# Block weights laid on diagonals by DMAs in pieces of 64 B instead of masked copies by VectorE and ScalarE

**Trace summary.** One profiled execution on the slowest core, in us unless ns is written; L12 is line 12 of the kernel. 1 busy time (PEld: TensorE's weight loads), 2 busy tenths in 40 slices (PEclk: granted clock), 3 DMA queues, 4 the chain that ended last, 5 costly groups with the idle time before them and its releaser, 6 DMA issues.

```text
span 156.0 us, 2682 instructions; the slowest of 8 cores (152.2 to 156.0 us)
## 1 busy us (share of the span) xinstructions
PE 130.8 (84%) x1054; PEld 129.4 (83%) x1054; DVE 130.8 (84%) x174; ACT 77.0 (49%) x126; POOL 84.6 (54%) x74
## 2 busy tenths in 40 slices
PE   6904996949931998945999999999999999999991
PEld 6904985939921997945999999999999999999991
DVE  2089999999999999999988778999998077777773
ACT  0049449742730358848029482667677795900000
POOL 8145994971998999999999999920000000000000
PEclk9995799995997599997799999999999999999999
DMA  2789999997555541402900000000000036777786
GB/s 60 135 308 307 312 321 335 345 251 233 202 168 206 210 170 51 129 2 88 315 0 4 0 0 0 4 0 0 0 4 0 0 137 273 296 299 294 305 328 230
DMA packets 8148, 24.66 MB, mean 158 GB/s; under 512 B 1072, under 2 KB 2096, under 8 KB 8136
## 3 DMA queue, kind: packets, MB, share of 16 engines
q1 hardware_dynamic: 8136, 24.50, 45.7%
HBM read 16.11 MB, written 8.39 MB: 157 GB/s over the span
## 4 chain that ended last, share of the span: by engine, by line
PE 52%; DVE 37%; DMA 4%; issue 4%; SPq 0%; DVEq 0%
PE PS L408 52%; DVE W L342 27%; DMA R<-in_row_right_dram 4%; DVE R L166 3%; DVE R L169 2%; DVE R L168 2%; DVE R L329 1%; DVE diag_dve L160 1%; SPq L197 0%; DVE X L374 0%; DVE Y L374 0%; DVE WI L363 0%; DVEq L140 0%
## 5 line engine op out<-in xcount | busy, mean ns | idle before, releaser
L408 PE MATMUL PS<-X,W 128*128 128x128 f32 x512 | 66.7, 294 | 20.5 <-issue 8.3
L408 PEld LDWEIGHTS PS<-X,W 128*128 128x128 f32 x512 | 65.5, 208 | 21.7 <-issue 16.4
L342 DVE TENSOR_SCALAR W<-R,mask 128x512 f32<-128x512 f32 (+1 forms) x75 | 59.3, 864 | 0.2
L408 PE MATMUL PS<-Y,W 128*128 128x128 f32 x512 | 57.8, 273 | 0.0
L408 PEld LDWEIGHTS PS<-Y,W 128*128 128x128 f32 x512 | 57.7, 188 | 0.0
L296 ACT ACTIVATE W<-R,mask 128x512 f32<-128x512 f32 (+1 forms) x61 | 36.2, 675 | 16.4 <-PE PS L408 11.4
L166 POOL TENSOR_TENSOR R<-L,R 128x512 f32<-128x512 f32 (+1 forms) x24 | 27.6, 1170 | 11.9 <-DMA R<-in_row_right_dram 5.0
L374 DVE TENSOR_TENSOR X<-PS,X 128x512 f32<-128x512 f32 x32 | 22.1, 692 | 11.3 <-PE PS L408 11.1
L290 ACT ACTIVATE Y<-PS 128x512 f32<-128x512 f32 x32 | 20.0, 637 | 21.3 <-PE PS L408 21.3
L290 ACT ACTIVATE X<-PS 128x512 f32<-128x512 f32 x32 | 19.7, 617 | 11.6 <-PE PS L408 11.6
L374 DVE TENSOR_TENSOR Y<-PS,Y 128x512 f32<-128x512 f32 x32 | 21.4, 699 | 3.5 <-PE PS L408 3.4
(11 more groups left out here) (13 smaller groups left out, 9.8 us busy)
## 6 DMA issues: line engine op xcount, KB each, us to landing
X<-in_x_dram SPq DMA_DIRECT2D x16, 512.0 KB, 16.8
out_dram<-X SPq DMA_DIRECT2D x13, 512.0 KB, 2.9
R<-in_col_right_dram SPq DMA_DIRECT2D x7, 512.0 KB
R<-in_row_right_dram SPq DMA_DIRECT2D x5, 512.0 KB
out_dram<-X SPq DMA_DIRECT2D x6, 256.0 KB, 2.4
R<-in_row_right_dram SPq DMA_DIRECT2D x2, 256.0 KB, 6.6
L<-in_col_left_dram SPq DMA_DIRECT2D x2, 192.0 KB, 15.1
L<-in_row_left_dram SPq DMA_DIRECT2D x1, 192.0 KB
```

What stands on the lines that cost most here:

```text
L342: nc.vector.tensor_scalar(W[:, batch % WEIGHT_SLOTS, first:first + count, p, :], R[:, batch % RIGHT_SLOTS, 0, first:first + count], mask[: ...
L408: last = nc.tensor.matmul(dst, W[:, batch % WEIGHT_SLOTS, within + v].rearrange("q p n -> q (p n)"), src, start=True, stop=True)
```

**Timings so far.**

| | before |
|---|---|
| time, median of 3 runs | 156.54 us (155.91 to 157.2) |
| span of the profiled execution, slowest core | 156.0 us |
| spans of the 8 cores | 152.2 to 156.0 us |
| TensorE busy | 130.8 us (84%) |
| VectorE busy | 130.8 us (84%) |
| ScalarE busy | 77.0 us (49%) |
| GpSimd busy | 84.6 us (54%) |
| DMA packets and bytes | 8,148, 24.66 MB |
| chain that ended last | TensorE matmuls 52%, VectorE 37%, DMA 4%, issue 4% |

**Task.**

```python
wI = w + eye(16)
ret = einsum('BGMTS,GMN->BGNTS', x, wI)
ret += einsum('BGITS,BTGIM->BGMTS', einsum('BGMTS,BTGIM->BGITS', x, qw1), qw2)   # row t, rank 2
ret += einsum('BGITS,BSGIM->BGMTS', einsum('BGMTS,BSGIM->BGITS', x, kw1), kw2)   # column s, rank 2
ret += x * qdd[t] + x * kdd[s]
```

**Modification.** W's three slots are zeroed once. Only the diagonal blocks are then written, by DMAs from SBUF to SBUF: for each batch eight DMAs, one for each group of 16 partitions, each of 16 x 32 pieces of 16 float32 (64 B). The zeros stay, since every batch writes the same places. Rows' blocks for both layers are made once, in RR, whose partitions hold 2 layers x 4 batches x 16 channels, in two halves, by VectorE. Columns' blocks are made in CR by GpSimd alone. X is loaded by DMAs that ScalarE issues. TensorE runs more matmuls on the identity before its first real one; their results are not used. The host prepares the row and column factors in the new order.

```diff
+        RR = sb("RR", [P, RANK, BATCH, CH])
+        RL = sb("RL", [P, FACTORS, BATCH])
+        RD = sb("RD", [P, HALF, CH])
+        CR = sb("CR", [P, BATCHES, RANK, BATCH, CH])
+        CL = sb("CL", [P, LAYERS, FACTORS, COLS])
+        CD = sb("CD", [P, COLS, CH])
...
+                def load_right_of_columns(layer, nth):
+                    if layer:
+
+                        slot, uses = (BATCHES + nth) % WEIGHT_SLOTS, (BATCHES + nth) // WEIGHT_SLOTS + 1
+                        sp.wait_ge(spread_done[slot], SPREAD * uses)
+                    sp.dma_start(CR[:, nth].rearrange("q i t n -> q (i t n)"),
+                                 col_right[layer, nth].unsqueeze(1).broadcast_to([GROUPS, CH, VALUES])
+                                 ).then_inc(col_right_loaded[nth], DMA)
+
+                def load_left_of_columns(layer):
+                    sp.dma_start(CL[:, layer].rearrange("q i s -> q (i s)"), col_left[layer]
+                                 ).then_inc(col_left_loaded[layer], DMA)
+
+                def wait_free(batch):
+                    if batch == 0:
+                        sp.wait_ge(zeroed_dve, 2)
+                    elif batch == 1:
+                        sp.wait_ge(zeroed_pool, 1)
+                    elif batch == 2:
+                        sp.wait_ge(zeroed_dve, 3)
+                    else:
+                        sp.wait_ge(full, BANKS_BATCH * (batch - WEIGHT_SLOTS + 1))
+
+                def spread(batch, first, end, signal):
                     step, nth = divmod(batch, BATCHES)
-                    signal = right_loaded[batch % RIGHT_SLOTS]
-                    if batch >= RIGHT_SLOTS:
-                        wait_spread(sp, batch - RIGHT_SLOTS)
-                    if batch in SHUFFLED:
-
-                        sp.wait_ge(right_zeroed, 1)
-                        src = (row_right[step // LAYERS, nth].unsqueeze(0).broadcast_to([GROUPS, VALUES])
-                               if step in (0, 3) else col_right[step // LAYERS, nth])
-                        sp.dma_start(R[0:P:CH, batch % RIGHT_SLOTS].rearrange("q i t n -> q (i t n)"), src
-                                     ).then_inc(signal, DMA)
-                        return
-                    src = (row_right[step // LAYERS, nth].unsqueeze(0).broadcast_to([P, VALUES]) if step in (0, 3) else
-                           col_right[step // LAYERS, nth].unsqueeze(1).broadcast_to([GROUPS, CH, VALUES]))
-                    sp.dma_start(R[:, batch % RIGHT_SLOTS].rearrange("q i t n -> q (i t n)"), src).then_inc(signal, DMA)
-
-                def load_first_right(first, count, signal):
-                    src = row_right[0, 0].rearrange("(i v) -> i v", i=RANK)[:, CH * first:CH * (first + count)]
-                    sp.dma_start(R[:, 0, :, first:first + count].rearrange("q i t n -> q i (t n)"),
-                                 src.unsqueeze(0).broadcast_to([P, RANK, CH * count])).then_inc(signal, DMA)
-
-                load_left(0, 0, 1, left_start)
-                load_first_right(0, START, right_start)
-                load_first_right(START, BATCH - START, right_loaded[0])
-                load_x(0)
-                load_left(0, 1, BATCHES, left_loaded[0])
-                load_right(2)
-                load_right(1)
-                load_x(1)
-                for batch in (4, 3):
-                    load_right(batch)
+                    for g in range(GROUPS):
+                        here = slice(CH * g, CH * (g + 1))
+                        if STEPS[step] in ("rows0", "rows1"):
+                            at = BATCHES * (step // LAYERS) + nth
+                            made = RR[CH * at:CH * (at + 1), 0, first:end]
+                        else:
+                            made = CR[here, nth, 0, first:end]
+                        sp.dma_start(W[here, batch % WEIGHT_SLOTS, first:end, g], made).then_inc(signal, DMA)
+
+                def spread_rows(batch):
+                    wait_free(batch)
+                    spread(batch, 0, BATCH, spread_done[batch % WEIGHT_SLOTS])
+
+                def spread_columns(batch):
+                    sp.wait_ge(columns_made, batch - BATCHES + 1)
+                    wait_free(batch)
+                    spread(batch, 0, BATCH, spread_done[batch % WEIGHT_SLOTS])

+                sp.dma_start(RL[:, :, :].rearrange("q i t -> q (i t)"), row_left).then_inc(row_left_loaded, DMA)
+                for h in range(HALVES):
+                    for i in range(RANK):
+                        sp.dma_start(RR[:, i, HALF * h:HALF * (h + 1)].rearrange("q t n -> q (t n)"),
+                                     row_right[h, i].unsqueeze(1).broadcast_to([LAYERS * BATCHES, CH, HALF * CH])
+                                     ).then_inc(row_right_loaded[h], DMA)
+                sp.wait_ge(rows_made, 1)
+                sp.wait_ge(zeroed_dve, 1)
+                spread(0, 0, HALF, first_spread)
+                sp.wait_ge(rows_made, 2)
+                sp.wait_ge(zeroed_dve, 2)
+                spread(0, HALF, BATCH, spread_done[0])
+                load_left_of_columns(0)
                 sp.dma_start(WI[:, :, :].rearrange("q l n -> q (l n)"),
                              w.unsqueeze(0).broadcast_to([GROUPS, CH, LAYERS * CH])).then_inc(w_loaded, DMA)
+                spread_rows(1)
+                load_right_of_columns(0, 0)
+                spread_rows(2)
+                load_right_of_columns(0, 1)
+                load_right_of_columns(0, 2)
+                spread_rows(3)
+                load_right_of_columns(0, 3)
+                load_left_of_columns(1)
+                for batch in range(BATCHES, 2 * BATCHES):
+                    spread_columns(batch)
+                    load_right_of_columns(1, batch - BATCHES)
+                for batch in range(2 * BATCHES, 3 * BATCHES):
+                    spread_columns(batch)
+                for batch in range(3 * BATCHES, ALL_BATCHES):
+                    spread_rows(batch)
...
+                nc.gpsimd.memset(W[:, 1].rearrange("q t g n -> q (t g n)"), 0.0).then_inc(zeroed_pool, 1)
+
+                pool.wait_ge(delta_ready, 1)
+                for layer in range(LAYERS):
+
+                    pool.wait_ge(col_left_loaded[layer], DMA)
+                    pool.wait_ge(w_loaded, DMA)
+                    if layer:
+                        pool.wait_ge(columns_made, BATCHES)
+                    else:
+                        chained(nc.gpsimd.tensor_tensor(WI[:, :, :], WI[:, :, :],
+                                                        delta[:, :].unsqueeze(1).broadcast_to([P, LAYERS, CH]),
+                                                        ALU.add))
+                    for n in range(CH):
+                        steps[0] += 1
+                        nc.gpsimd.tensor_scalar(CD[:, :, n], CL[:, layer, RANK], delta[:, n:n + 1],
+                                                WI[:, layer, n:n + 1], ALU.mult, ALU.add).then_inc(pool_step, 1)
+                    pool.wait_ge(pool_step, steps[0])
+                    for nth in range(BATCHES):
+                        pool.wait_ge(col_right_loaded[nth], DMA * (layer + 1))
+                        here = slice(BATCH * nth, BATCH * (nth + 1))
+                        left = CL[:, layer, 0:RANK, here].unsqueeze(3).broadcast_to([P, RANK, BATCH, CH])
+                        chained(nc.gpsimd.tensor_tensor(CR[:, nth], CR[:, nth], left, ALU.mult))
+                        chained(nc.gpsimd.tensor_tensor(CR[:, nth, 0], CR[:, nth, 0], CR[:, nth, 1], ALU.add))
+                        nc.gpsimd.tensor_tensor(CR[:, nth, 0], CR[:, nth, 0], CD[:, here], ALU.add
+                                                ).then_inc(columns_made, 1)
...
+                for j in range(CHUNKS):
+                    act.dma_start(X[:, CHUNK2 * j:CHUNK2 * (j + 1)].rearrange("q a s c -> q (a s c)"), x[j]
+                                  ).then_inc(x_loaded[j], DMA)
...
-                def spread(batch, share, first=0, count=BATCH):
-                    wait_made(act, (batch, first, count))
-                    wait_slot(act, batch)
-                    for p in range(GROUPS - share, GROUPS):
-                        nc.scalar.activation(W[:, batch % WEIGHT_SLOTS, first:first + count, p, :],
-                                             R[:, batch % RIGHT_SLOTS, 0, first:first + count], ACT.Copy,
-                                             scale=mask[:, p:p + 1]).then_inc(act_spread, 1)
-
...
-                def spread(batch, share, first=0, count=BATCH):
-                    wait_made(dve, (batch, first, count))
-                    wait_slot(dve, batch)
-                    for p in range(share):
-                        nc.vector.tensor_scalar(W[:, batch % WEIGHT_SLOTS, first:first + count, p, :],
-                                                R[:, batch % RIGHT_SLOTS, 0, first:first + count], mask[:, p:p + 1],
-                                                None, ALU.mult).then_inc(dve_spread, 1)
-
```

(172 more changed lines are left out.)

36 lines of the change are left out of this document (2 added, 34 removed).

**Estimate beforehand.** The prediction took TensorE's matmuls as the bound: about 10 us to first blocks, 7 us for half a batch, 118 us of matmuls and 3 us of last addition and store make 138 us; sharing with X makes 148 us, range 137 to 180.

**Outcome.** The kernel now needs 27.2% more time.

The kernel became slower: 199.5 us (median of 4 runs, 198.68 to 200.99) against 156.87 us before on the same chip, a ratio of 1.2725 with a 95% interval of 1.2637 to 1.2813. The profiled execution has a span of 196.8 us against 156.0 us, so 40.8 us have to be found.

The account below looks back on a forecast made before the run.

Parts of the forecast that it names:

- The masked copies go, and with them VectorE's hold on the pace: Weight making: the change removes 59.3 us of VectorE copies and 36.2 us of ScalarE copies; VectorE had set the pace until 71.85 us.
- All 1,024 passes take 118 us: TensorE's matmuls: all passes at 0.115 us each need 118 us, or 7.4 us for a batch of 32 matmuls.
- Eight issues per batch take 4.8 us: SyncE's queue: eight piece DMAs at about 0.6 us an issue take 4.8 us a batch, inside 7.4 us of matmuls.
- A piece costs 15 to 20 ns of an engine: DMA engines: an estimated 15 to 20 ns for each 64 B piece, so 4 to 5 us a batch.
- About 10 us to the first made blocks: Start of the kernel: the first made blocks were expected after about 10 us, the first term of the sum.
- Sharing the engines with X makes batches 0 to 3 late by about 10 us: Early batches: X takes about 26 us of all DMA engines, shared with early spreads, which adds about 10 us.
- the sum's 17 us: Start of matmuls: about 10 us to the first made blocks, then 7 us to issue and land half a batch.
- The other side: DMA rival: pieces cost 30 ns or alternate with X's packets; 123 us of DMA, end near 172 us; chance of slower 0.40.

**Why the prediction was wrong.**

The prediction was 148 us, with a range of 137 to 180 us; the kernel takes 199.5 us. The main cause: the 64 B pieces share the DMA engines with transfers in 4 KB packets, and an engine that has both takes about one packet of each in turn, so that a piece costs the time of a 4 KB packet. With X loading beside them, in a run that held X back until the rows' factors had landed, the pieces' queue moved 1,717 packets in 20 us and X's 1,697, 85 per us each; alone, in the kernel after, the pieces' queue moved 751 per us. With X in packets of 1 KB the pieces moved at 312 per us and X's packets at 251, and the kernel took 192.9 us.

Point by point:

- *The masked copies go, and with them VectorE's hold on the pace.* Right: VectorE's busy time fell from 130.8 to 55.4 us. It bought nothing, because the weights' DMAs took its place on the path.
- *All 1,024 passes take 118 us.* Right as a size: with few gaps, 384 passes took 46.0 us and 512 took 57.9 us. The lower clock after gaps comes on top, but the kernel before lost as much to it: its passes were busy for 66.7 + 57.8 = 124.5 us, against 124.9 us after.
- *Eight issues per batch take 4.8 us.* Nearly right without company: 5.6 us. Behind loads of 512 KB in the same queue they took 8 to 12 us.
- *A piece costs 15 to 20 ns of an engine.* Off, on the safe side: 38.8% of 16 engines for 18 us and 13,520 packets make 8.3 ns each. The Trainium skill's page "DMA: Bandwidth & Descriptors" says, under "Why small descriptors are slow (HBM only)", that transfers from SBUF to SBUF don't suffer the penalty of small descriptors. Measured, they were slower by the byte all the same: 64 B in 8.3 ns are 7.7 GB/s of an engine, where X's 4 KB packets, 3.08 MB in 10 us at 94.5% of 16 engines, came to 20.4 GB/s.
- *About 10 us to the first made blocks.* They were made at 19.6 us, since the rows' factors, beside X, landed at 18.0 us. With X held back until they were in, they landed at 5.6 us, and TensorE still started only 3.7 us earlier, at 37.4 us, for the pieces then waited for X.
- *Sharing the engines with X makes batches 0 to 3 late by about 10 us.* This is the step that failed. It took X's 26 us and the pieces' few microseconds as times to be added up. Beside X a piece costs 16 engines / 85 per us = 188 ns. A half batch is 128 pieces for each engine, and all of X is 128 packets for each engine, so the pieces end about when X ends. The first real matmul started at 41.1 us instead of the sum's 17 us, and instead of 14.0 us before: 27.1 of the 40.8 us. With all of X but its first chunk held back until the first half batch had landed, TensorE started at 15.7 us, but X then starved the next half batch until 38.2 us, and the total stayed at 198.5 us.
- *Nothing was charged for the columns' factors, nor for a wait of the stores.* Each 512 KB load in SyncE's queue made the next eight piece DMAs 2 to 3 us longer, and in columns0 each reload also waits for a batch to land before the next one is issued. With these loads on ScalarE's queue TensorE's gaps fell from 19.8 to 3.9 us, but the start moved from 41.1 to 56.5 us, for a total of 192.2 us. As it was, the kernel after needed 144.7 us from its first real matmul to the end of its last one, 5.9 us more than before. The stores, which now stand behind the last pieces, add 7.8 us at the end. Issued from the other queue they run into the pieces, and the kernel took 202.6 us.
- *The other side was named: a piece that costs 30 ns or takes turns one for one with X's packets, and 172 us.* The second mechanism was the right one. But the 172 us came from the first, 30 ns for each of 4,096 pieces an engine, and from adding DMA times up. What a turn costs beside X, 188 ns, was not put in, nor that TensorE stands idle at the start, nor the loads within the pieces' own queue and the stores' wait.

The best of the variants, with X in packets of 1 KB and the columns' factors issued by ScalarE, took 182.7 us, still 17% more than the kernel before.

The Trainium skill's page "DMA: Bandwidth & Descriptors", section "Queues, rings and completion order", says that an engine goes round between the queues with work, packet by packet, and that a packet is typically 9 to 17 descriptors. This case agrees with the turns. It doesn't agree with the length for these pieces: with 9 or more of them to a turn, 848 packets of X would have let over 7,000 pieces pass, and 852 did, from 25 to 35 us in the run that held all of X but its first chunk back until the first half batch had landed.

In the kernel after, the turns alone don't give 41.1 us, for of X's 2,048 packets 1,108 had moved when SyncE began to issue the pieces, and 1,453 when the first piece moved. A single engine that was behind does. From 36 to 39.5 us X's queue still moved this (DMA view):

```profile
q10 hardware_dynamic: 24, 0.09, 6.0%
```

6.0% of 16 engines is one engine. By the trace's semaphore records 13 of the 16 parts of X's last load had landed by 32.4 us and the others at 36.1, 36.5 and 40.0 us; of the 128 parts of the first half batch 123 were in by 38.4 us, and the last five came between 40.2 and 41.0 us. A DMA is complete only with its last part, so the engine that was behind set the start.

What is not settled: why that engine was behind. In the run with X held back until the factors had landed, the parts of X's last load came between 35.3 and 38.4 us, so what ran beside X's first half may be at its root; no run isolated it. Nor is it known why the first piece moved 4.6 us after SyncE began to issue (24.2 against 19.6 us), and only 1.4 us after it in the run that held all of X but its first chunk back. Nor was it tried to put the columns' factors and the stores in 1 KB packets as well, or to spread the factors' loads over all 16 engines.

**What to carry to other kernels.**

Price a DMA of tiny pieces by what else runs on the DMA engines while it runs: alone by its own rate, beside a bulk transfer by the bulk's packets, one piece for each. Before tiny pieces go on the path that feeds TensorE, count the pieces per engine against the bulk packets per engine in the same stretch; if they are as many, the pieces end when the bulk ends. A queue of their own, which the pieces had here, doesn't spare them that; an earlier issue by 12 us gained 3.7 us, and bulk packets of a quarter of the length gained 13.0 us at the start and 6.6 us in all. And a busy engine that leaves the path is worth only as much as what comes next on it allows.

**What the runs showed of the hardware.**

- Two queues with work on the same DMA engines moved about one packet each in turn whatever their lengths: 1,697 packets with 6.18 MB against 1,717 with 0.10 MB in 20 us, 848 against 852 in 10 us of another run, and 1,334 packets of 1 KB against 1,200 in 5 us of a third.
- A load of 512 KB in 4 KB packets whose source is read by 16 partitions each kept 53% of the 16 DMA engines busy and reported eight parts on landing, where X's loads reported 16.
- A 64 B copy from SBUF to SBUF took 8.3 ns of one engine, and the rate of 751 per us was set by the issue: a DMA of 512 pieces took 0.63 us of SyncE's queue, and one of 256 pieces 0.61 us, so that for these two sizes the price is per DMA and not per piece.
- In the kernel after, the stretches of 64 passes that followed gaps of 3.50, 4.01 and 5.82 us took 9.0, 10.1 and 8.8 us instead of 7.4. The granted clock was 0.50 in the first 3.4 us after the gap of 4.01 us and in the first 2.2 us after the one of 5.82 us. The warm-up matmuls here ended at 14.2 us; the granted clock was 0.50 by 20 us, and the first real pass came at 41.1 us, so they warmed nothing.
